# Two chained attention layers: gate kept in the place of the scores, single turns for SyncE's loads, and new turn orders on five engines

**Trace summary.** How to read it: one execution, slowest core, us unless ns; L and a number is a source line. 1 busy time by engine, 2 the same in 40 slices (tenths; PEclk the granted TensorE clock), 3 DMA queues, 4 the chain that set the end, 5 groups by cost and what they waited for, 6 DMA issues and landing times.

```text
span 2352.6 us, 35007 instructions
## 1 busy us (share of the span) xinstructions
PE 1904.7 (81%) x10552; PEld 1407.4 (60%) x10552; DVE 1828.8 (78%) x3327; ACT 1139.1 (48%) x1906; POOL 946.6 (40%) x1629
## 2 busy tenths in 40 slices
PE   4566577888889797989988897978797878878877
PEld 3223255666657575767766675756575655657665
DVE  1566769897988979798989889797979889795631
ACT  1244454656455554646564545555464645453221
POOL 1213335354543434453535435344444344352311
PEclk8667589999999898999999898989998988989998
DMA  7577444444535353434434453535444353433000
GB/s 232 122 137 139 87 85 98 74 91 82 101 76 101 77 122 67 87 78 88 99 69 104 77 117 72 98 68 102 69 85 82 70 109 68 89 63 63 1 11 5
DMA packets 658348, 203.77 MB, mean 87 GB/s; under 512 B 595388, under 2 KB 655536, under 8 KB 657904
## 3 DMA queue, kind: packets, MB, share of 16 engines
q1 hardware_dynamic: 654831, 201.52, 42.5%
q10 hardware_dynamic: 3328, 0.01, 0.1%
HBM read 43.76 MB, written 19.25 MB: 27 GB/s over the span
## 4 chain that ended last, share of the span: by engine, by line
DVE 41%; PE 35%; issue 11%; DMA 5%; SPq 3%; POOL 3%; ACT 2%; DVEq 0%; POOLq 0%; ACTq 0%
PE work L1364 15%; DVE scaled_row L1038 13%; PE work L1374 12%; DVE Pn L1056 7%; DMA PT<-Pn 4%; DVE scs L1197 2%; DVE scs L1126 2%; DVE nmx L1120 2%; PE outps L1446 2%; PE work L1357 2%; DVE st L1061 2%; DVE lsum L1240 1%; DVE hids L1150 1%; DVE hids L1183 1%; DVE lsum L1103 1%
## 5 line engine op out<-in xcount | busy, mean ns | idle before, releaser
L892 ACT ACTIVATE E<-rowps,ebias,der 128x1024 f32<-128x1024 f32 x512 | 616.6, 1205 | 692.4 <-DVE scaled_row L1038 595.5
L1038 DVE TENSOR_SCALAR_CACHE_REDUCE scaled_row<-rowps,der 128x1024 uint8<-128x1024 f32 x512 | 645.2, 1277 | 139.6 <-PE rowps L1419 136.8
L1056 DVE TENSOR_SCALAR Pn<-E,rowinv 128x1024 int16<-128x1024 f32 x512 | 418.9, 825 | 101.3 <-DMA PT<-Pn 81.6
L736 POOL TENSOR_TENSOR rowinv<-rowden,minus 128x1 f32<-128x1 f32 x512 | 336.0, 656 | 92.6 <-POOL rowden L733 90.1
L733 POOL TENSOR_TENSOR rowden<-rowsum,raw 128x1 f32<-128x1 f32 x512 | 136.5, 267 | 550.5 <-ACT E L892 547.7
L1419 PE MATMUL rowps<-KC,QP 16*128 16x512 bf16 x1024 | 178.8, 424 | 172.4 <-ACT E L892 159.9
L1364 PE MATMUL work<-hTs,ff_w_sb 128*128 128x256 f32 x1024 | 235.9, 387 | 1.2 <-ACT hTs L866 1.2
L1364 PEld LDWEIGHTS work<-hTs,ff_w_sb 128*128 128x128 f32 x1024 | 192.8, 192 | 36.6 <-issue 11.7
L1419 PEld LDWEIGHTS rowps<-KC,QP 16*128 16x128 bf16 x1024 | 39.0, 92 | 292.2 <-ACT E L892 194.6
L1374 PE MATMUL work<-VW,pTs 128*128 128x256 f32 x640 | 177.6, 437 | 3.4 <-ACT pTs L965 2.8
L1528 PE MATMUL work<-K,hids 128*128 128x154 f32 x1024 | 149.7, 300 | 17.6 <-DVE scs L1197 16.1
(11 more groups left out here) (143 smaller groups left out, 3126.1 us busy)
## 6 DMA issues: line engine op xcount, KB each, us to landing
PT<-Pn SPq DMA_TRANSPOSE x512, 3.1
VW<-vw_dram SPq DMA_DIRECT2D x8, 640.0 KB, 5.4
vw_dram<-scs SPq DMA_DIRECT2D x32, 154.0 KB
xa<-in_x SPq DMA_DIRECT2D x17, 256.0 KB, 3.1
QP<-q_dram SPq DMA_DIRECT2D x128, 32.0 KB, 2.1
oT<-OS SPq DMA_DIRECT2D x256, 16.0 KB, 1.8
xs<-in_x SPq DMA_DIRECT2D x16, 256.0 KB, 2.9
out<-xns SPq DMA_DIRECT2D x16, 256.0 KB, 2.5
```

The costliest lines, as they stand in the source:

```text
L736: nc.gpsimd.tensor_tensor(rowinv[:, n:n + 1], rowden[:, n:n + 1], minus1[:], ALU.pow).then_inc(row_inv.sem, 1)
L892: nc.scalar.activation(E[:, slot, :], rowps[n % 2][:], ACT.Exp, bias=ebias[:, n:n + 1], scale=der[:, AL1:AL1 + 1], accum_out=rowsum[:, n:n ...
L1038: nc.vector.tensor_scalar(scaled_row[:, n % 2, :], rowps[n % 2][:], der[:, NAL1:NAL1 + 1], 3.0e38, ALU.mult, ALU.min, accum_out=ebias[:, n ...
L1056: nc.vector.tensor_scalar(Pn[:, place, :], E[:, ring(k)[0], :], rowinv[:, k:k + 1], 255.0, ALU.mult, ALU.min).then_inc(row_round.sem, 1)
```

**Timings so far.**

- median of 3 runs: 2358.61 us (2352.96 to 2361.55)
- the profiled execution's own time: 2354.36 us
- its span: 2352.6 us
- TensorE busy: 1904.7 us, 81%
- VectorE busy: 1828.8 us, 78%
- ScalarE busy: 1139.1 us, 48%
- GpSimd busy: 946.6 us, 40%
- chain that ended last: VectorE 41%, TensorE 35%, issue 11%, DMA 5%

**Computes.**

```python
# layer 0: quantised self-attention over 1024 keys, cross-attention over 77 context rows, gated GELU
h1 = ln(x); x = attn(h1, h1, a1...) + x        # 16 heads of 16; probabilities rounded to 8 bits
h2 = ln(x); x = attn(h2, context, a2...) + x
a, g = split(ln(x) @ ff_w1 + ff_b1)
x = a * gelu(g) @ ff_w2 + ff_b2 + x
# layer 1: cross-attention with rotated queries over the same context, gated SiLU
q = rope(rmsnorm(x) @ Wq); k = rope(rmsnorm(ctx) @ Wk); v = rmsnorm(ctx) @ Wv
x = x + softmax(q k / 8 + mask) v @ Wo
h = rmsnorm(x)
x = x + (silu(h @ Wgate) * (h @ Wup)) @ Wdown
```

**Change tried.** Three things. Layer 1's tanh of the gate is written to the place of the last four score tiles (`scs[:, 3:7]`, as `hidg`) instead of `hid0`; so low's gate in `hid0` waits only for the last score matmul of layer 1, and the next unit's first scores wait for the product of gate and up. SyncE's loads of queries (q), of the next batch's keys and values (k) and its output moves (o) get letters of their own, which were tied to the tile turns t before. And the five strings are new; the parts and their numbers are the same.

```diff
         "PE": (
-            "vrhhhprrhprprpphvrrhhhhllrvhhhhrrhhhvhrlrlrhhhrllhhhhhhrrhllhhrhhrlvvlrrrhlrlhhhvhlllrllhlrrllhh"
-            "hlrrvlllllrrhrrllrl"),
+            "rvhrhhrrhpvrpppphrrhhhhrrllhhhhrhhhvvrhlrlrrhhhlrlhhhhhhrrhllhhlhlhrrvvhlrrlhhhhlllrrllhlrllvrhh"
+            "lhvrrlllrrllhrrllrl"),
         "DVE": (
-            "npbnpnbbhnnbbhnbnhnbhhhlnbhhhlnbhhbhnhhbssnbnshsnlbblnhhblnbnlbhnbhbblnnllnblllnnlbblnhbnlhbhlhn"
-            "bbnnnbblnhbnnbblll"),
+            "npbnbnpbnhbbnnhbbnhhnhnhblhhhhnlbhbhhbnshsbnsnbsbhnnbllnhhnllbbnhblnbhlllbnbnllnnllbbhnblnnlhbhh"
+            "nbnbnblnbnhbbnllbl"),
-        "ACT": "eeepeeppeehpoeeeeohhelhhelehheehheeleoeeehllhhlehhlleleleelleolelleee",
-        "POOL": "ipiiiihipiplilihhiihihhhllihhiipiihiiililliliiihlhiihhiiiiil",
-        "SP": "htlthlthhhttthhlttppttttttttpptttttttttttttttth",
+        "ACT": "eeeeepopepehpeeeeehhhelheolehheehheleeelhhlohelehhllleleeeleellelleoe",
+        "POOL": "iipiiihlpiiiiplhiihhihhlhliihhiiiiihliiiplllihiiliihihhliiii",
+        "SP": "tkltltkkttlqphhhttohthhttktqphtttttttktotpttttpkkktkotqttttqkktkoth",
...
+        hidg = scs[:, 3:7].rearrange("p r h k -> p (r h k)")[:, 0:FC * CH].rearrange("p (m n) -> p m n", m=FC)
...
-            for n in range(ROWT):
-                yield 2 * n + 0.01
-                if tiles(parts, n - 2):
-                    turn(n - 2)
-                if n in (1, 3) and parts["attn"]:
-                    queries(sp, v, 1, (n - 1, n))
-                if n in (2, 4, 5, 7) and parts["attn"]:
-                    keys(sp, v, 1, ((2, 4, 5, 7).index(n),))
...
+            def turns():
+                for n in range(ROWT):
+                    yield 2 * n + 0.01
+                    if tiles(parts, n - 2):
+                        turn(n - 2)
...
+            return {"t": turns(), "q": query_loads(), "k": batch_loads(), "o": output_rows()}
...
-                nc.gpsimd.tensor_tensor(h, hid0[:, 2 * i:2 * i + 2, :].rearrange("p c n -> p (c n)"), h, ALU.mult
+                nc.gpsimd.tensor_tensor(h, hidg[:, 2 * i:2 * i + 2, :].rearrange("p c n -> p (c n)"), h, ALU.mult
...
                 if i == 0:
-                    silu_ready.wait(act, u - 1, 4)
+                    h_filled.wait(act, u - 1, item(HIGH_ITEMS, "sc1", 3) + 1)
...
-                nc.scalar.activation(hid0[:, 2 * i:2 * i + 2, :].rearrange("p c n -> p (c n)"), ps[:], ACT.Tanh, scale=0.5
+                nc.scalar.activation(hidg[:, 2 * i:2 * i + 2, :].rearrange("p c n -> p (c n)"), ps[:], ACT.Tanh, scale=0.5
...
                             mask_in.wait(dve, u, 16)
+                            silu_ready.wait(dve, u, 0)
...
-                h = hid0[:, 2 * i:2 * i + 2, :].rearrange("p c n -> p (c n)")
+                h = hidg[:, 2 * i:2 * i + 2, :].rearrange("p c n -> p (c n)")
```

More of the change, by code:

```diff
@@ L545, in turn @@
                                        ).then_inc(turned_in[e].sem, 16)
-            for n in range(ROWT):
-                yield 2 * n + 0.01
-                if tiles(parts, n - 2):
-                    turn(n - 2)
-                if n in (1, 3) and parts["attn"]:
-                    queries(sp, v, 1, (n - 1, n))
-                if n in (2, 4, 5, 7) and parts["attn"]:
-                    keys(sp, v, 1, ((2, 4, 5, 7).index(n),))
-                if n in (17, 19) and parts["more"]:
-                    queries(sp, v, 2, (n - 17, n - 16))
-                if n == 6 and parts["attn"]:
+            def turns():
[3 more added lines that the diff above has]
+                        turn(n - 2)
@@ new lines, in query_loads, with batch_loads @@
+            def query_loads():
+                for i, n in enumerate((1, 3, 17, 19)):
+                    yield 2 * n + 0.02
+                    if parts["attn"] if i < 2 else parts["more"]:
+                        queries(sp, v, 1 + i // 2, (2 * (i % 2), 2 * (i % 2) + 1))
+            def batch_loads():
+                for i, n in enumerate((2, 4, 5, 7)):
+                    yield 2 * n + 0.03
+                    if parts["attn"]:
+                        keys(sp, v, 1, (i,))
+                yield 2 * 7 + 0.04
+                if parts["attn"]:
@@ L558, in attn_sync @@
                     probs_used.wait(sp, v, 0)
                     values_in(sp, v, 3)
[L560 to L568, removed]
@@ L569, in attn_sync @@
-                quad = (n - LAG - 9) // 8
-                if (n - LAG - 9) % 8 == 0 and (parts["old"] if quad < 0 else parts["attn"]):
-                    output(quad)
+                for i in range(4):
+                    yield 2 * (21 + 2 * i) + 0.03
+                    if parts["more"]:
+                        if i == 0:
+                            qk_out.wait(sp, (v + 1) // PARTS * PARTS + PARTS - 1, qk_out.per)
+                            v_out.wait(sp, (v + 1) // PARTS * PARTS + PARTS - 1, v_out.per)
+                        keys(sp, v, 2, (i,))
@@ new lines, in batch_loads, with output_rows @@
+                for quad in range(3):
+                    yield 2 * (28 + quad) + 0.03
+                    if parts["more"]:
+                        probs_used.wait(sp, v, 4 * (quad + 1))
+                        values_in(sp, v + 1, quad)
+            def output_rows():
+                for quad in range(-1, H // 4 - 1):
+                    yield 2 * (8 * quad + LAG + 9) + 0.05
+                    if parts["old"] if quad < 0 else parts["attn"]:
+                        output(quad)
+            return {"t": turns(), "q": query_loads(), "k": batch_loads(), "o": output_rows()}
@@ L692, in step @@
             def step(v, parts):
-                run_step(parts, sp, v, "SP", {"t": attn_sync(sp, v, parts)}, setup_sync, pre_sync, low_sync, high_sync)
+                run_step(parts, sp, v, "SP", attn_sync(sp, v, parts), setup_sync, pre_sync, low_sync, high_sync)
                 if parts["setup"]:
```

**Predicted.** The order of turns between TensorE and VectorE, neither full, was taken to bound the kernel. A gain of 2 us a step over some 13 full steps, 26 us, with little in setup and tail, gave 2333 us, range 2295 to 2368.

**Outcome.** The edit cost 0.94% of the run time.

| | before | after |
|---|---|---|
| median | 2359.28 us (4 runs) | 2380.49 us (2378.54 to 2382.67, 4 runs) |
| ratio to before | 1 | 1.0094, 95% interval 1.0079 to 1.0109 |
| span of the profiled execution | 2352.6 us | 2380.9 us |
| mean granted TensorE clock | 0.889 | 0.877 |

A forecast was written before the change was run, and what follows sets the result against it.

The forecast's parts named there:

- The waits named: Waits at TensorE's three score tiles and VectorE's three roundings in a row, 6.96 + 4.81 = 11.8 us a step, to be taken away.
- three score tiles in a row: TensorE's tiles 18, 19, 20: with two PSUM buffers the second and third wait for exponentials, 2.83 and 4.13 us.
- three roundings in a row: On VectorE the third waits 2.54 us for the transposing DMA, with 2.27 us for scores right behind it.
- the sum: TensorE's and VectorE's idle stretches added to 11.8 us a step, of which a sixth, 2 us a step, counted as gain.
- The other side: Rounding or score tile behind a late part: new stall of 2 us a step, 2385 us; slower by over 0.5%, chance 0.17.
- SyncE's own turns: SyncE's separate turns for its transfers were said to matter only where a transfer stands behind a wait; no size given.
- the forecast of 0.65 us a step for the gate: Low's gate waited for GpSimd's product once, 2.6 us, in four steps; its new place removes 0.65 us a step at most.

**Why the prediction was wrong.**

**The waits named did go, for the most part.** The prediction said that the new orders would break up three score tiles in a row on TensorE (7.0 us of waits for exponentials in a step) and three roundings in a row on VectorE (4.8 us of waits). They did: over 580 to 2000 us TensorE's wait for exponentials fell from 98.3 to 23.0 us, VectorE's for the transposing DMA from 39.9 to 5.0 us and for score tiles from 66.0 to 27.4 us.

**The step that failed is the sum.** It added idle time of TensorE to idle time of VectorE and took a sixth of the 11.8 us for the gain, 2 us a step. What the runs showed in its place is 1.7 us lost: over nine middle steps a step took 129.2 us before and 130.9 us after. Other waits took the place of those that went. TensorE stood still for 17.2 us of such a step before and for 18.1 us after, VectorE for 17.0 and 16.4 us. And the sum had no term for the clock, which made TensorE's own work longer (below).

The sum never asked which engine sets the pace where each wait stands. From layer 1's first scores to its up projection VectorE was busy for 59.8 of 62.4 us in one middle step of the kernel before and TensorE for only 50.3; there TensorE waits beside a nearly full VectorE. From the up projection to the next scores TensorE was busy for 63.0 of 65.5 us and VectorE for 52.6; there the triple rounding waited. Each of the two waits stood on the engine that had time to spare. That they cost little there is read from these busy times, and one run agrees: with most of GpSimd's products left out of the kernel before, VectorE's busy time in the VectorE-filled stretch fell by 1.4 us and the stretch by 1.5 us, with TensorE's waits for exponentials as long as ever (105.7 us over 580 to 2000 us, 98.3 without the cut). Over nine steps this stretch took 63.1 us before and 63.5 us after: no gain.

**The main cause of the loss** is the new orders in the part of the step from layer 1's last attention parts on. With this part alone put back to the orders of before, the kernel took 2362.9 us (1.0020 of before) instead of 2380.5, 17.6 of the 21.2 us. With this part alone new it took 2399.6 us, so the two parts of the step do not add up, but the new order of this part costs time with either front. It places TensorE's long wait, 5.8 us for low's probabilities in the step below and 4.9 us on average, right ahead of the stretch that TensorE fills:

```profile
1198.65 5.77 PE L1384 MATMUL work<-hTs,Wgate_sb 128*128 128x256 f32 x26
1210.21 1.44 PE L1501 MATMUL work<-identb,pps 128*128 128x128 bf16 x12 [5.79 <-POOL pps L796]
1211.59 0.61 PE L1439 MATMUL rowps<-KC,QP 16*128 16x512 bf16 x4
1212.13 1.03 PE L1501 MATMUL work<-identb,pps 128*128 128x128 bf16 x8
1212.96 3.05 PE L1384 MATMUL work<-hTs,Wup_sb 128*128 128x256 f32 x8
```

Behind that wait the granted clock is down to half (1.2 of 2.4 GHz), and the up projection begins on it (the clock is the 0.50 or 1.00 in each line):

```profile
1210.21:1212.96 2.75, 2.75 (x25) 2.12 (x25) 1.01 (x3) 1.17 (x2) 0.99 (x2) 0.50 0.78 149
1212.96:1215.19 2.23, 2.23 (x7) 1.79 (x6) 2.23 (x4) 1.34 (x2) 0.00 (x0) 0.50 0.49 114
1215.19:1221.16 5.97, 5.42 (x42) 3.65 (x41) 4.13 (x9) 3.60 (x7) 3.01 (x5) 1.00 0.59 44
```

The up projection's matmuls took 432 ns on average and 382 before. The Trainium skill's page "TensorE: Matmul & The Clock Gate", section "HAM oscillation — how this bites in real kernels", describes matmuls that start on the lower clock behind a wait and lose half of the time spent on it; the trace agrees in kind, with the 432 ns beside the 382 ns.

In eight middle steps the half clock reached 1.8 to 3.7 us into the TensorE-filled stretch; before it reached into it in none, and stood in it in one of the eight, near its end. Over nine steps that stretch grew from 66.1 to 67.3 us, with 355 and 356 matmuls in one step before and after. An estimate from these figures: half of the 2.6 us that the half clock reached in, on average over the nine, is 1.3 us, about as much as the stretch grew. Before, TensorE's long waits for exponentials ended some 15 and 20 us ahead of the up projection, and the clock was back 9.5 us ahead of it:

```profile
1188.65:1193.75 5.10, 5.10 (x15) 3.50 (x16) 4.88 (x9) 2.75 (x6) 1.84 (x3) 0.50 0.53 106
1193.75:1203.26 9.51, 8.59 (x64) 6.28 (x62) 8.84 (x15) 7.19 (x13) 4.55 (x7) 1.00 0.20 38
```

Two more runs agree. With one 1.0 us product of probabilities and values moved from behind the first of the four parts of the up projection into the wait, the kernel took 2363.2 us. With low's second transposes put back as well it took 2361.3 us. In the trace of that run four of eight middle steps had no half clock in this stretch and took 65.8 to 66.2 us; the four others had 2.1 to 3.5 us of it and took 66.8 to 67.8 us. That the clock sets this difference is read from traces, and no run held the clock by itself; how the 17 us of the moved part divide into its 1.0 us a step and the clock stays open.

**The other side was named, and its number came near by another way.** The prediction's rival was a rounding or a score tile put behind a part that comes late, and with it a new stall of 2 us a step, 2385 us, with a chance of 0.17. The 2380.5 measured is near that. But the waits of roundings and of score tiles shrank; what came to stand late were low's transposes behind its probabilities, low's second query projection and the GELU gate, and the half clock was no part of that rival. The waits were counted where they left, not where they would stand next.

**What is not the whole loss.** VectorE's roundings grew from 825 to 895 ns, 34.5 us over the kernel, beside GpSimd's work. With most of that work left out in both kernels the roundings took 770 and 775 ns, and the changed kernel was still 26.1 us behind. So the roundings are not the whole loss. The run does not show that they have no part in it, as the distance then stood elsewhere: over nine middle steps 2.0 us of it in the VectorE-filled stretch and 0.3 us in the other, where it had been 0.4 and 1.2 us. The Trainium skill's page "SBUF — State Buffer", section "Who interferes with whom", says that an instruction of this kind (`tensor_scalar`) can contend with GpSimd when its operands meet certain conditions; the runs agree, with 895 against 775 ns.

**SyncE's turns and the gate's place.** The prediction called SyncE's own turns of little weight. The four other orders of before with SyncE's new order took 2424.5 us: ScalarE's output part then waited up to 6.6 us in each step for SyncE to move the outputs before it. Neither SyncE's turns nor the gate's place was run by itself, so the forecast of 0.65 us a step for the gate is neither shown nor refuted. But the traces show a gain at the end of a batch. In the kernel before, the TensorE-filled stretch of the two middle steps there took 68.5 and 67.7 us and 65.1 to 65.9 us in the steps beside them, and VectorE's wait for the transposing DMA in it 5.1 and 6.0 us in place of some 3. In the changed kernel these two took 67.0 and 66.7 us, no more than their neighbours, and with the four old orders, SyncE's new turns and the gate's new place 67.3 and 66.2 us, again no more. So SyncE's turns, the gate's place or both are worth some 2 to 3 us in such a step, as far as these traces tell, and the loss in the other steps is the larger for it.

**What to carry to other kernels.**

Cut a step into the stretches that different engines fill, and count a wait only where the waiting engine is the one that fills its stretch; idle time summed over engines and stretches is not time to be won. When an order is changed, ask where the wait will stand next: behind a long wait of TensorE right ahead of its densest stretch, the half clock falls on work that sets the pace, as it did here. Work that has its data can stand in such a wait, as one product of probabilities and values did here, but set ahead of its data it holds up all behind it (2403 us against 2363 us, one place apart in TensorE's order).

**What the runs showed of the hardware.**

Steps of the same code in one execution can differ by where the half clock falls: neighbouring stretches differed by 2.0 us (65.77 and 67.80) with a granted clock of 1.00 and 0.97. Executions of one program can spread as well: with the moved part in the wait they ran from 2356 to 2380 us, and from 2353 to 2375 us with low's second transposes put back too, where the kernel before stays within 2351 to 2363 us. The mean granted clock of an execution does not follow its time (0.881 at 2353 us, 0.887 at 2369 us, 0.882 at 2375 us), so the cause of that spread is not shown. And a wait that is cleared on an in-order engine can come back whole at the next join: with the parts that TensorE waited for put earlier on the other engines, 46.4 and 49.1 us of its waits went to 12.1 and 8.4 us, and 51.2 us for another engine and 51.4 us more for exponentials (23.0 to 74.4) took their place.
